# Layer 3's neighbour sums: vector parts beside the path products, two 256-column sums a tile

### What is the reference?

```python
tpw = (r @ M4).reshape(-1, 4, C)          # C = 64
x0, x1 = up0[snd], up1[snd]
sh0, sh1 = edge_sh[:, 0], edge_sh[:, 1:]
m0e = tpw[:, 0] * x0 * sh0[:, None] + tpw[:, 3] * jnp.einsum('ecx,ex->ec', x1, sh1) * inv3
m1e = tpw[:, 1][:, :, None] * x0[:, :, None] * sh1[:, None, :] + tpw[:, 2][:, :, None] * x1 * sh0[:, None, None]
msg0 = jax.ops.segment_sum(m0e, rcv, num_segments=n)
msg1 = jax.ops.segment_sum(m1e, rcv, num_segments=n)
```

### What does the change do?

`XS` and `join` go. `PQ` grows from two to five parts a tile: the vector product, the scalar product, and behind it the three vector parts, which ScalarE now writes there, with one signal a tile. The scalar and vector parts lie side by side, so the second sum of a tile takes them with 256 columns. A group's first sum waits for `messages` of its group, and each tile's second sum waits for ScalarE's signal. On VectorE the parts of group g + 1 now stand in front of additions 0, 2 and 4 of group g, and the scalar product of group g + 2 in front of addition 6. On TensorE the path weights stand behind other tiles than before.

```diff
@@ -2765,12 +2765,13 @@
     H = B // 2
     NG = NT // B
     GW = D + C3
+    PW = 5 * C3
     RP = 4
     with Phase(nc, "sum3") as ph:
         s_w, s_wm, s_z, s_sh, s_ch = (ph.sem(n) for n in ("w", "wm", "z", "sh", "ch"))
         s_hid, s_oh = ph.sems_of("hid", 2), ph.sems_of("oh", 2)
-        s_tp, s_ts, s_q, s_t1, s_m, s_xs, s_msg, s_mm, s_acc = (
-            ph.sem(n) for n in ("tp", "ts", "q", "t1", "m", "xs", "msg", "mm", "acc"))
+        s_tp, s_ts, s_q, s_t1, s_m, s_xs, s_mm, s_acc = (
+            ph.sem(n) for n in ("tp", "ts", "q", "t1", "m", "xs", "mm", "acc"))
         s_g = [ph.pool_dma_sem(f"g{i}") for i in range(3)]
         W4 = ph.sb("W4", [128, 4 * C3])
         hid = ph.ring("hid", 2, [128, H * 128])
@@ -2778,8 +2779,7 @@
         G = ph.ring("G", 3, [128, B * GW])
         tmp = ph.sb("tmp", [128, B * 3 * C3])
         TS = ph.ring("TS", 2, [128, B * 2 * C3])
-        PQ = ph.ring("PQ", 2, [128, B * 2 * C3])
-        XS = ph.ring("XS", 2, [128, B * 3 * C3])
+        PQ = ph.ring("PQ", 2, [128, B * PW])
         M = ph.ring("M", 2, [128, B * D])
         pT = [ph.stack.enter_context(nc.psum_tensor(f"{ph.name}_pT{i}", [128, 1024], F32)) for i in range(2)]
         pS = ph.ps("pS", RP)
@@ -2836,14 +2836,14 @@
 
                     act.wait_ge(s_t1, 2 * g + half + 1)
                     if g >= 2:
-                        act.wait_ge(s_msg, g - 1)
+                        act.wait_ge(s_mm, B * (g - 1))
                     for t in range(half * H, half * H + H):
                         k = g * B + t
                         for a in range(3):
-                            last = act.activation(rows(XS, g, 3 * C3)[:, t, a * C3:(a + 1) * C3],
-                                                  rows(PQ, g, 2 * C3)[:, t, 0:C3], ACT.Copy,
+                            last = act.activation(rows(PQ, g, PW)[:, t, (a + 2) * C3:(a + 3) * C3],
+                                                  rows(PQ, g, PW)[:, t, 0:C3], ACT.Copy,
                                                   scale=hdr[:, k * HB + SH + 1 + a:k * HB + SH + 2 + a])
-                    last.then_inc(s_xs, 1)
+                        last.then_inc(s_xs, 1)
 
                 for half in range(2):
                     scaled(0, half)
@@ -2871,15 +2871,15 @@
                     k = g * B + t
                     if t == 0:
                         pe.wait_ge(s_oh[g % 2], 16 * (g // 2 + 1))
-                        pe.wait_ge(s_msg, g + 1)
+                        pe.wait_ge(s_m, 2 * g + 2)
                     if k >= RP:
                         pe.wait_ge(s_acc, k + 1 - RP)
                     oh = OH[g % 2][:, t * P:(t + 1) * P]
                     pe.matmul(pS[k % RP][0:P, 0:D], oh, rows(M, g, D)[:, t, :], start=True, stop=False)
-                    pe.matmul(pS[k % RP][0:P, 0:C3], oh, rows(PQ, g, 2 * C3)[:, t, C3:], start=False,
-                              stop=True).then_inc(s_mm, 1)
-
-                behind = ((), (), (0,), (1,), (2, 3), (4,), (5, 6), (7,))
+                    pe.wait_ge(s_xs, k + 1)
+                    pe.matmul(pS[k % RP][0:P, 0:D], oh, rows(PQ, g, PW)[:, t, C3:], start=False, stop=True).then_inc(s_mm, 1)
+
+                behind = ((), (0,), (1,), (2,), (3, 4), (5,), (6,), (7,))
                 pe.wait_ge(s_wm, 1)
                 for t in range(B):
                     path_weights(0, t)
@@ -2918,9 +2918,8 @@
                     v.wait_ge(s_ts, 2 * g + half + 1)
                     if g >= 2:
                         v.wait_ge(s_mm, B * (g - 1))
-                        v.wait_ge(s_xs, 2 * g - 3 + half)
                     ts = slice(half * H, half * H + H)
-                    v.tensor_tensor(rows(PQ, g, 2 * C3)[:, ts, :].rearrange("p t (a c) -> p t a c", a=2),
+                    v.tensor_tensor(rows(PQ, g, PW)[:, ts, 0:2 * C3].rearrange("p t (a c) -> p t a c", a=2),
                                     rows(G, g, GW)[:, ts, :].rearrange("p t (a c) -> p t a c", c=C3)[:, :, 0:5:4, :],
                                     pT[half][:].rearrange("p (t a c) -> p t a c", t=H, c=C3)[:, :, 0:2, :],
                                     ALU.mult).then_inc(s_t1, 1)
@@ -2936,12 +2935,6 @@
                                     w[:, :, C3:2 * C3].unsqueeze(2).to_broadcast([128, B, 3, C3]),
                                     ALU.mult).then_inc(s_m, 1)
 
-                def join(g):
-                    m = rows(M, g, D)
-                    v.wait_ge(s_m, 2 * g + 2)
-                    v.wait_ge(s_xs, 2 * g + 2)
-                    v.tensor_tensor(m[:, :, C3:D], m[:, :, C3:D], rows(XS, g, 3 * C3), ALU.add).then_inc(s_msg, 1)
-
                 def add(g, t, b):
                     k = g * B + t
                     v.wait_ge(s_mm, k + 1)
@@ -2950,26 +2943,24 @@
                     a = acc[:, ds(b * D, D)]
                     v.tensor_tensor(a, pS[k % RP][0:P, 0:D], a, ALU.add).then_inc(s_acc, 1)
 
-                for g in range(-1, NG):
-                    more = g + 1 < NG
-                    if g >= 0:
-                        blocks = blocks_of(v, regs, blk_i, g * B)
-                    if more:
-                        scalar_product(g + 1)
-                    for t in range(B if g >= 0 else 0):
+                scalar_product(0)
+                paths(0, 0)
+                paths(0, 1)
+                messages(0)
+                scalar_product(1)
+                for g in range(NG):
+                    blocks = blocks_of(v, regs, blk_i, g * B)
+                    for t in range(B):
+                        if g + 1 < NG:
+                            if t == 0:
+                                paths(g + 1, 0)
+                            if t == 2:
+                                paths(g + 1, 1)
+                            if t == 4:
+                                messages(g + 1)
+                        if g + 2 < NG and t == 6:
+                            scalar_product(g + 2)
                         add(g, t, blocks[t])
-                        if more and t == 1:
-                            paths(g + 1, 0)
-                        if more and t == 3:
-                            paths(g + 1, 1)
-                        if more and t == 5:
-                            messages(g + 1)
-                    if g < 0:
-                        paths(0, 0)
-                        paths(0, 1)
-                        messages(0)
-                    if more:
-                        join(g + 1)
                 v.wait_ge(s_acc, NT)
 
 
```

### Where does the old version spend its time?

How to read it: one execution, slowest core, us unless ns; L and a number is a source line. 1 busy time by engine, 2 the same in 40 slices (tenths; PEclk the granted TensorE clock), 3 DMA queues, 4 the chain that set the end, 5 groups by cost and what they waited for, 6 DMA issues and landing times. The chain is left out here.

```text
span 8067.8 us, 97673 instructions
## 1 busy us (share of the span) xinstructions
PE 5429.0 (67%) x18184; PEld 3658.9 (45%) x18185; DVE 4073.6 (50%) x10852; ACT 2959.1 (37%) x9262; POOL 3242.9 (40%) x3234
## 2 busy tenths in 40 slices
PE   1004664754765777499477779777799689988455
PEld 1002443433433334366355569433577466666324
DVE  7215775035556554411278863677312455555653
ACT  1004553103443442233156652565333343344220
POOL 4777772113773773011356630677000244444000
PEclk8556665887887886599755555666799665555677
DMA  3104222313553442200120000234000132223000
GB/s 107 34 13 55 51 49 37 98 53 107 173 173 94 122 122 56 104 29 30 45 21 1 1 1 0 83 105 98 12 12 8 54 93 91 90 92 91 9 6 19
DMA packets 442854, 492.32 MB, mean 61 GB/s; under 512 B 262939, under 2 KB 337622, under 8 KB 442599
## 3 DMA queue, kind: packets, MB, share of 16 engines
q0 software_dynamic: 146816, 293.58, 14.4%
q1 hardware_dynamic: 295785, 196.01, 8.6%
HBM read 393.03 MB, written 96.14 MB: 61 GB/s over the span
## 5 line engine op out<-in xcount | busy, mean ns | idle before, releaser
L1174 POOL DMA_INDIRECT conv_G<-table,hdr x880 | 833.0, 947 | 491.3 <-issue 223.1
L2816 POOL DMA_INDIRECT sum_G<-table,hdr x440 | 492.8, 1120 | 1324.8 <-POOLq L62 767.0
L1265 PE MATMUL conv_pS<-conv_G,conv_OH 128*125 128x256 f32 x1760 | 639.1, 461 | 359.5 <-issue 192.9
L2138 PE MATMUL max_pS<-ident,max_msk 128*125 128x128 f32 x1760 | 526.1, 455 | 174.4 <-ACT max_msk L2123 160.8
L1232 DVE TENSOR_TENSOR g_acc<-conv_pS,g_acc 125x256 f32 x880 | 373.3, 424 | 506.3 <-PE conv_pS L1265 500.3
L1265 PEld LDWEIGHTS conv_pS<-conv_G,conv_OH 128*125 128x125 f32 x1760 | 310.8, 212 | 682.3 <-issue 332.1
L2396 POOL DMA_INDIRECT sum_G<-table,sum_cur x440 | 416.6, 947 | 473.8 <-ACT sum_cur L2412 341.9
L1201 ACT ACTIVATE conv_G<-conv_G,hdr 128x256 f32<-128x256 f32 x880 | 426.1, 504 | 425.3 <-DMA conv_G<-table,hdr 422.9
L2106 POOL DMA_INDIRECT max_G<-tscore,max_cur x440 | 415.0, 943 | 340.0 <-ACT max_cur L2126 136.8
L2138 PEld LDWEIGHTS max_pS<-ident,max_msk 128*125 128x125 f32 x1760 | 402.1, 318 | 298.6 <-DVE max_top L2172 145.7
L2878 PE MATMUL sum_pS<-sum_M,sum_OH 128*125 128x256 f32 x880 | 482.6, 647 | 78.7 <-issue 74.5
(11 more groups left out here) (542 smaller groups left out, 11744.3 us busy)
## 6 DMA issues: line engine op xcount, KB each, us to landing
onehots<-conv_OH SPq DMA_DIRECT2D x55, 500.0 KB, 3.1
sum_OH<-onehots SPq DMA_DIRECT2D x55, 500.0 KB, 3.6
exp_w<-in_L_ffn_w SPq DMA_DIRECT2D x16, 1024.0 KB
f_W<-in_L_ffn_W SPq DMA_DIRECT2D x16, 1024.0 KB
conv_G<-table,hdr POOLq DMA_INDIRECT x880, 2.8
hidden<-conv_hs SPq DMA_DIRECT2D x55, 256.0 KB, 2.8
sum_hid<-hidden SPq DMA_DIRECT2D x55, 256.0 KB, 4.0
table<-g_acc SPq DMA_DIRECT2D x15, 625.0 KB
```

Of the source, the lines that this page charges most:

```text
L1174: pool.indirect_dma_start(out=G[u][:], out_offset=None, in_=table, in_offset=bass.IndirectOffsetOnAxis(ap=hdr[:, k * HB + SRC:k * HB + SRC ...
L1265: pe.matmul(pS[k % RP][0:P, 0:D], OH[g % 2][:, u * P:(u + 1) * P], G[u][:], start=True, stop=True).then_inc(s_mm, 1)
L2138: last = pe.transpose(pS[u % RP][0:P, h * 128:(h + 1) * 128], msk[u % 4][:, h * P:(h + 1) * P], C["ident"][:])
L2816: pool.indirect_dma_start(out=G[g % 3][:, t * GW:t * GW + D], out_offset=None, in_=table, in_offset=bass.IndirectOffsetOnAxis(ap=hdr[:, k ...
```

### How long did it take before?

| | us |
|---|---|
| median of three runs | 8047.19 |
| lowest to highest | 8033.72 to 8060.12 |
| the profiled execution, its own time | 8069.41 |
| its span in the trace | 8067.8 |
| TensorE busy in the span | 5429.0 (67%) |
| VectorE busy in the span | 4073.6 (50%) |
| ScalarE busy in the span | 2959.1 (37%) |
| GpSimd busy in the span | 3242.9 (40%) |

### Did it help?

The edit saved 1.4% of the run time.

| | before | changed |
|---|---|---|
| median, us | 8053.65 (4 runs, 8033.72 to 8085.07) | 7943.31 (4 runs, 7935.11 to 7950.46) |
| ratio | 1 | 0.9859, 95% interval 0.9824 to 0.9894 |
| the profiled execution, its own time | 8069.41 | 7950.46 |
| first path matmul to last sum, us | 6408.2 to 7505.6 | 6401.2 to 7387.9 |
| mean granted clock in the stage | 0.58 | 0.80 |

The kernel became faster by 1.4%, about 110 us. All of it lies in the sum stage, whose matmuls now span 987 us instead of 1097 us.

A forecast was written before the change was run, and what follows sets the result against it. TensorE and its clock were taken to bound the sum stage: 0.85 x 14.1 + 0.15 x 25.4 = 15.8 us a group, 870 us for the stage, 220 us less than now. Predicted 7825 us, range 7700 to 8150.

The forecast's parts named there:

- That TensorE sets the pace: Sum stage: TensorE, busy 968 of 1090 us, sets the pace; VectorE 616, GpSimd 477, ScalarE 440.
- The prices of a tile: Sum stage: two sums plus a path matmul, 2 x 0.53 + 0.70 us at high clock, 2 x 0.98 + 1.22 at low.
- the share: Sum stage: some 85% of groups expected at the high clock, giving 15.8 us a group.
- the new order takes out the pause at each group's start: TensorE at group starts: join (1.75 us on VectorE) and its wait go, removing 1.71 us of idleness where the clock fell.
- the prediction's mechanism: Sum stage: without the group-start pause and with more 128-row sums, the high clock holds for most groups, 220 us less.
- That a pause is where the clock falls, and that more 128-row work holds it up: TensorE's sum stage: clock fell at group-start pauses and rose in sums alone; 192 more columns a tile favour high clock.
- The strongest way to the other side: Sum stage: 64-row path matmuls keep the clock low, stage 1400 us, kernel about 8360; chance of slower by over 0.3%: 0.21.

### Why the direction was right and the size was not

The prediction forecast 7825 us, some 220 us less; measured were 7943.31 us, 110 us less (ratio 0.9859, 0.9824 to 0.9894). That lies within its range of 7700 to 8150, but is half of the gain that was forecast.

**The main cause of the gain is TensorE's clock, and it takes two parts of the change together.** In the sum stage the granted clock rose from 0.58 to 0.80 of full, and the stage went from 1097 to 987 us. The wider second sum alone, put into the old kernel, raised the clock to 0.70 and left the time where it was (ratio 1.0004). The new order without the join, with the second sum kept at 64 columns, left the clock at 0.51 and also brought nothing (ratio 1.0003). Only both together gain. What the wider sum does is seen in how long the clock stays low after a fall: about 10 us in the changed kernel, but nearly the whole stage in the same kernel with 64 columns (low in 1056 of 1070 windows of 1 us), and about 38 us in the old one. With the wider sum in the old order it was 24 us, and with the changed kernel's path weights back behind their old tiles about 20 us, so their places bear on it; why was not isolated.

**That TensorE sets the pace: right.** It was busy 879 of 990 us after the change, the next busiest engine, VectorE, 539.

**The prices of a tile: right.** The prediction counted two sums at 0.53 us and a path matmul at 0.70 us at most, 1.76 us a tile at the high clock. Measured were 0.53, 0.52 and 0.63 us, 1.68 us. A group all at the high clock was put at 14.1 us; with no pause and the clock at 1.00 it took 719 / 55 = 13.1 us. At the low clock a tile was put at 2 x 0.98 + 1.22 = 3.18 us; one measured 3.15 us (6999.57 to 7002.72). What the sum had wrong was the share: some 85% of the groups were put at the high clock, with no number to work it from, and in the changed kernel 60% of the windows of 1 us ran at it. And it held no term for idle time, of which 111 us came.

**The step that failed: "the new order takes out the pause at each group's start".** The join's pause went, and so did the old kernel's second one, at the first path matmul behind VectorE's product; behind that one 12 of the old 24 falls came, and the prediction named only the first. But another came in their place. The change issues each group's path weights one tile earlier, behind the second tile instead of the third. Their input is fetched by SyncE, whose program puts that transfer behind the one for the one-hot matrices, and that one waits until the last sum of the group before is done. The transfer was sent for at 7008.67 us and TensorE got on at 7012.84, after 2.01 us of idleness. Behind the stage's start this wait is 101.8 us in 50 pauses, where the whole idle time before was 122 us. The prediction put it at nothing, without a reason: it weighs the engines' work and names no transfer. With SyncE asking for these rows a group ahead, and nothing else changed, the kernel took 7683.96 us (ratio 0.9536), with TensorE busy 634 of 640 us in a stretch. That is 141 us less than forecast: with this pause out, the prediction's mechanism carried further than it had counted on. With the path weights put back behind their old tiles instead, it took 7796.18 us, and the pause shrank from 2.04 to 1.25 us.

So the pause cost more than its own length. The stage took 987 us with it and 719 us with SyncE asking ahead, 268 us less. Idle time makes up (990 - 879) - (720 - 705) = 96 us of that; the rest is the same matmuls being busy 879 us instead of 705 us, at a mean clock of 0.80 instead of 0.98. Each of the 36 falls of the clock came right behind such a pause, and without the pause there was none. The Trainium skill, page "TensorE: Matmul & The Clock Gate", section "HAM oscillation — how this bites in real kernels", tells of the same pattern: a wait for a transfer in each turn of a loop of matmuls takes the clock down again and again, and a loop rearranged to do more matmuls before it waits keeps it. This trace agrees on the pattern, with 36 falls behind pauses of about 2 us and none without; the waits in the page's case are longer, some 3 to 5 us.

**That a pause is where the clock falls, and that more 128-row work holds it up: both bear on it, neither is enough.** Every fall that was counted, in any of the kernels, came at a pause of TensorE or right behind one. Not every pause brought one: a pause of 0.95 us put back at each group's start, with the rows still sent for ahead, left the clock at 1.00 and cost the stage 764 - 719 = 45 us, its own length. With the rows sent for ahead and the second sum at 64 columns, the clock was 0.59 with TensorE busy 624 of 640 us, and the kernel took 7897.59 us: 192 columns less work a tile made it 214 us slower. There TensorE ran ahead of VectorE and waited for it; each of 10 falls came right behind such a wait of about 1.5 us, and the clock then stayed low for 64 to 68 us of work without a pause. With 256 columns and the rows sent for ahead VectorE kept up, all but four waits of under 0.5 us. So the wider sum spares TensorE a pause and, after a fall, brings the clock back sooner. Whether 64 columns would keep the high clock if nothing ever held TensorE up, no run shows.

**The strongest way to the other side**, a clock kept low all through by the 64-row path matmuls, at about 8360 us, did not come. But the fear had ground: in the changed order with 64 columns the mean clock was 0.51.

### What carries over to other kernels?

When a change moves a consumer ahead in one engine's program, go through every producer's program as well, the one that issues transfers too: a request that stands behind an unrelated wait can come late as soon as its consumer moves, or as soon as the wait that covered it goes. Where the granted clock of TensorE lies between its two levels, price a change at both, and look for what stands before each fall and how long the clock takes to come back; here, added matmul columns cost nothing in one order and saved time in another. A change that brings nothing by each part alone can still gain by both together, so test the parts together as well as apart.

### What was not expected of the hardware?

- A stretch in which TensorE was busy 624 of 640 us, by the profile, ran at a mean granted clock of 0.59, and 68 us of it without a pause at 0.50; with the second sum of each tile at 256 columns instead of 64, it was busy 634 of 640 us and ran at 1.00.
- Pauses of 0.95 us, 52 of them, left the clock at 1.00, where both sums had 256 columns; in the kernel before, where the second had 64, it fell 12 times right behind pauses of 0.75 to 0.95 us. Behind pauses of about 2 us it fell 36 times in 55 groups of the changed kernel.
- The clock could be had for work: 192 columns more in each of 440 tiles took the old kernel's clock from 0.57 to 0.70 and cost no time (ratio 1.0004).
